# Routing four groups of the last expert layer inside the attention loop

## The edit

The last expert layer's groups become eight of 8 tiles, and its first four are routed inside the attention loop: statistics and roots when a sequence's output is final, then normalization, turning, router, top two, ranks and scatters at fixed steps of the loop. The router's tiles and semaphores move into an object that both phases use. Three of the attention's buffers shrink (the load of the first layer's results from two to one, the squares from 8 tiles to 2), the turned rows use the scan's input tile, and the routing's matrix products use the bank of the context (`psC`). The second layer skips its early routing. A row is normalized into one copy that serves its two scatters in turn, not two copies.

```diff
-        self.EARLY = 3
+        self.EARLY = early
...
-        yy = sb("yy", [P, 2, 2, TT, D])
+        yy = sb("yy", [P, 1, 2, TT, D])
...
-        sq = sb("sq", [P, TT, D])
+        sq = sb("sq", [P, 2, D])
...
+        fxn = sb("fxn", [P, 3 * TT, M.ROW])
...
         def sp_yy(sp, b):
-            if b >= 2:
-                sp.wait_ge(xc_done, b - 1)
+            if b >= 1:
+                sp.wait_ge(xc_done, b)
...
+                        if b >= 4:
+                            act.wait_ge(flogits_ready, min(M.EARLY, b - 3))
...
+            if pair >= 1:
+                act.wait_ge(sq_done, pair)
...
+        fxT = ema_in
+        logits, RT.bank = psC[:, 2 * TT * E:3 * TT * E], psC[:, 0:2 * TT * E]
+        NORM, TURN, LOGITS, EXP, TOP, RANKS, FIRST, SECOND, TABLE = 2, 3, 7, 8, 12, 15, 16, 19, 20
+        def routed(n):
+            for g in range(M.EARLY):
+                u = n - 2 * TT - TT * g
+                if 0 <= u <= TABLE + 2:
+                    yield g, u
+        def pool_froot(pool, b):
+            pool.wait_ge(fst_done, b + 1)
+            if b >= 1:
+                pool.wait_ge(froot_done, b)
+            nc.gpsimd.tensor_scalar(fvar[:, :], stats[:, b * TT:b * TT + TT, 1], LN_EPS, None, ALU.add).then_inc(fvar_done, 1)
+            pool.wait_ge(fvar_done, b + 1)
+            nc.gpsimd.tensor_tensor(frstd[:, b * TT:b * TT + TT], fvar[:, :], A["half"][:, :], ALU.pow).then_inc(froot_done, 1)
+        def fslot(g):
+            return g % 3 * TT
+        def dve_fnorm(dve, g, c):
+            if c == 0:
+                dve.wait_ge(froot_done, g + 1)
+                if g >= 3:
+                    dve.wait_ge(RT.scattered[g - 3], 16 * 2 * TT)
+                    dve.wait_ge(fT_ready, 2 * (g - 2))
+            for t in range(4 * c, 4 * c + 4):
+                i = nc.vector.tensor_scalar(fxn[:, fslot(g) + t, 0:D], X[:, g * TT + t, :], stats[:, g * TT + t, 0:1],
+                                            frstd[:, g * TT + t:g * TT + t + 1], ALU.subtract, ALU.mult)
+            i.then_inc(fnorm_done, 1)
+        def pe_fturn(pe, g, c, n):
+            pe.wait_ge(fnorm_done, 2 * g + c + 1)
+            pe.wait_ge(ct_done, (n - 1) // 2)
+            for t in range(4):
+                i = nc.tensor.transpose(psC[:, tile_cols(t)], fxn[:, fslot(g) + 4 * c + t, 0:D], ident[:, :])
+            i.then_inc(fT_ready, 1)
+        def act_fturn(act, g, c):
+            act.wait_ge(fT_ready, 2 * g + c + 1)
+            act.wait_ge(ema_done, min(BATCH, g + 4))
+            nc.scalar.activation(fxT[:, half(c)], psC[:, :], ACT.Copy).then_inc(fT_done, 1)
+        def pe_flogits(pe, g, n):
+            pe.wait_ge(fT_done, 2 * g + 2)
+            pe.wait_ge(ct_done, (n - 1) // 2)
+            for t in range(TT):
+                i = nc.tensor.matmul(logits[:, t * E:t * E + E], fxT[:, tile_cols(t)], const["wr"][:, :], start=True, stop=True)
+            i.then_inc(flogits_ready, 1)
+        def dve_flogits(dve, g):
+            dve.wait_ge(flogits_ready, g + 1)
+            if g >= 1:
+                dve.wait_ge(RT.ranks_ready, g)
+            nc.vector.tensor_copy(RT.flat(RT.lg, TT), logits).then_inc(flogits_done, 1)
+            dve.wait_ge(flogits_done, g + 1)
+        def act_fexp(act, g):
+            act.wait_ge(RT.shifted, g + 1)
+            nc.scalar.activation(RT.ex[:, 0:TT, :], RT.lg[:, 0:TT, :], ACT.Exp).then_inc(RT.exp_done, 1)
+        def pe_franks(pe, g, at):
+            n = TT * E
+            pe.wait_ge(RT.mask_done, g + 1)
+            pe.wait_ge(ct_done, (at - 1) // 2)
+            nc.tensor.matmul(RT.bank[:, 0:n], const["tri_r"][:, :], RT.mask[:, 0:n], start=True, stop=True)
+            nc.tensor.matmul(RT.bank[:, n:2 * n], const["ones_r"][:, :], RT.mask[:, 0:n], start=True, stop=True).then_inc(RT.ranks_ready, 1)
+        def dve_frow0(dve, g):
+            rows = fxn[:, fslot(g):fslot(g) + TT, :]
+            if g >= 1:
+                dve.wait_ge(frow1_done, g)
+            nc.vector.tensor_copy(rows[:, :, D + 1], const["ids"][:, 0, g * TT:g * TT + TT])
+            RT.dve_route(dve, g, 4, [rows[:, :, D], RT.share[:, 1, 0:TT]])
+            dve.sem_inc(frow0_done, 1)
+        def dve_frow1(dve, g):
+            rows = fxn[:, fslot(g):fslot(g) + TT, :]
+            dve.wait_ge(RT.scattered[g], 16 * TT)
+            nc.vector.tensor_copy(rows[:, :, D + 1], const["ids"][:, 1, g * TT:g * TT + TT])
+            nc.vector.tensor_copy(rows[:, :, D], RT.share[:, 1, 0:TT]).then_inc(frow1_done, 1)
+        def pool_fscatter(pool, g, r, h):
+            if h == 0:
+                if r == 0:
+                    pool.wait_ge(RT.slots_done, g + 1)
+                    pool.wait_ge(frow0_done, g + 1)
+                else:
+                    pool.wait_ge(frow1_done, g + 1)
+            for t in range(4 * h, 4 * h + 4):
+                pool.indirect_dma_start(persist["xsort"], bass.IndirectOffsetOnAxis(ap=RT.sidx[:, g * TT + t, r:r + 1], axis=0),
+                                        fxn[:, fslot(g) + t, :], None).then_inc(RT.scattered[g], 16)
+        def has_table(g):
+            return M.quota[g] > M.first_block(g)
+        def pe_routing(pe, n):
+            for g, u in routed(n):
+                if u in (TURN, TURN + 2):
+                    pe_fturn(pe, g, (u - TURN) // 2, n)
+                if u == LOGITS:
+                    pe_flogits(pe, g, n)
+                if u == RANKS:
+                    pe_franks(pe, g, n)
+        def psC_free(pe, n):
+            for g, u in routed(n):
+                if u in (TURN, TURN + 2):
+                    pe.wait_ge(fT_done, 2 * g + (u - TURN) // 2 + 1)
+                if u == LOGITS:
+                    pe.wait_ge(flogits_done, g + 1)
+                if u == RANKS:
+                    pe.wait_ge(RT.ranks_used, g + 1)
+        def act_routing(act, n):
+            for g, u in routed(n):
+                if u in (TURN, TURN + 2):
+                    act_fturn(act, g, (u - TURN) // 2)
+                if u == EXP:
+                    act_fexp(act, g)
+        def dve_routing(dve, n):
+            late = sorted(routed(n), reverse=True)
+            for g, u in late:
+                if u == LOGITS:
+                    dve_flogits(dve, g)
+            for g, u in late:
+                if u == RANKS:
+                    RT.dve_route(dve, g, 5)
+                    RT.dve_route(dve, g, 6)
+                if u == LOGITS:
+                    RT.dve_route(dve, g, 0)
+                if u in (NORM, NORM + 2):
+                    dve_fnorm(dve, g, (u - NORM) // 2)
+                if u == TOP:
+                    RT.dve_route(dve, g, 1)
+                    RT.dve_route(dve, g, 2)
+                if u == TOP + 1:
+                    RT.dve_route(dve, g, 3)
+                if u == TOP + 2:
+                    dve_frow0(dve, g)
+                if u == SECOND - 1:
+                    dve_frow1(dve, g)
+                if TABLE <= u <= TABLE + 2 and has_table(g):
+                    RT.dve_table(dve, g, u - TABLE)
+        def pool_routing(pool, n):
+            for g, u in routed(n):
+                if u in (FIRST, FIRST + 1):
+                    pool_fscatter(pool, g, 0, u - FIRST)
+                if u in (SECOND, SECOND + 1):
+                    pool_fscatter(pool, g, 1, u - SECOND)
...
                 if t % 2 == 0 and n >= 2:
+                    psC_free(pe, n - 1)
                     pe_pv(pe, n // 2 - 1)
...
+                pe_routing(pe, n)
...
                     act_ex(act, n + 2, 0)
                     act_ex(act, n + 2, 1)
+                act_routing(act, n)
...
-                if b >= 2 and t == 7:
+                if b >= 2 and t == 0:
                     dve_xst(dve, b - 2)
+                dve_routing(dve, n)
...
+                if b >= 2 and t == 0:
+                    pool_froot(pool, b - 2)
+                pool_routing(pool, n)
...
-            for g in range(M.EARLY):
+            for g in range(M.EARLY if first else 0):
...
-    M = Moe(T, D, E, F)
+    first = Moe(T, D, E, F, [16] + [8] * (TILES // 8 - 2), 3)
+    last = Moe(T, D, E, F, [8] * (TILES // 8), 4)
...
-            attention_phase(nc, persist, T, BATCH)
+            with nc.cleanup_on_exit():
+                attention_phase(nc, persist, T, BATCH, last, R)
         with nc.cleanup_on_exit():
-            moe_phase(nc, "ffn2_", persist, M, ins, False)
+            moe_phase(nc, "ffn2_", persist, last, R, ins, False)
```

More of the change, by code:

```diff
@@ L36, in __init__ @@
         self.SPLIT = 3 * F
-        sizes = [16] + [8] * ((self.TILES - 16) // 8)
         self.groups = []
@@ L49, in __init__ @@
         self.NB = self.quota[-1]
-        self.EARLY = 3
+        self.EARLY = early
         self.RING = 24
+        self.LONGEST = max(self.quota[g] - self.first_block(g) for g in range(len(sizes)))
         self.chunk0 = [at // 4 for at, _ in self.groups]
@@ L67, in moe_phase @@
+def moe_phase(nc, tag, persist, M, R, ins, first):
     T, D, E, F, FS = M.T, M.D, M.E, M.F, M.FS
```

(153 more changed lines are left out.)

276 lines of the change are left out of this document (181 added, 95 removed).

## What the kernel has to compute

```python
def expert_layer(x, Wr, Wg, Wu, Wd):                 # x: 8192 x 128
    scores = softmax(x @ Wr.T)                        # 8 experts
    k_scores, k_ids = top_k(scores, 2)
    k_w = k_scores / (k_scores.sum(-1) + eps)
    combine = (one_hot(k_ids, 8) * k_w[..., None]).sum(1)
    h = relu(x @ Wg[e].T) * (x @ Wu[e].T)             # for each expert e, 512 wide
    return sum over e of combine[:, e] * (h @ Wd[e].T)

x = x + 0.5 * expert_layer(layernorm(x))
x = x + attention(layernorm(x))                       # per sequence: two softmax maps, a scan, a bus over the mean
x = x + 0.5 * expert_layer(layernorm(x))
```

## Baseline

| what | value |
|---|---|
| time, median of 3 | 1755.02 us (1754.34 to 1755.73) |
| profiled execution | 1754.07 us, span 1752.0 us |
| PE busy | 1345.2 us, 77% |
| DVE busy | 1141.3 us, 65% |
| ACT busy | 972.5 us, 56% |
| POOL busy | 723.3 us, 41% |
| DMA | 232.04 MB |

### One profiled run, no edit

The page is one execution under the profiler, slowest core; times in us unless marked ns, Lnnn a source line. Parts: engine busy times, 40 slices in busy tenths (PEclk is TensorE's granted clock), DMA queues, the critical chain, the costliest instruction groups (busy, mean ns, idle before and its releaser), DMA issues. The chain is left out here.

```text
span 1752.0 us, 22321 instructions
## 1 busy us (share of the span) xinstructions
PE 1345.2 (77%) x6294; PEld 1028.2 (59%) x6294; DVE 1141.3 (65%) x2924; ACT 972.5 (56%) x1971; POOL 723.3 (41%) x700
## 2 busy tenths in 40 slices
PE   2169999899980678888888888874169999899950
PEld 2157777677760455665666666653157777677740
DVE  7858887566641567778767686756367887566632
ACT  3236666576751468668576675741036666576640
POOL 1764777544443121213122120012756777543444
PEclk9999999999995669889788888885589999999985
DMA  9766666766623000000000000000266666766629
GB/s 307 277 214 195 215 219 218 254 221 216 235 84 95 25 25 25 1 25 2 24 1 1 0 1 1 1 1 14 83 211 203 215 217 219 258 227 213 228 71 260
DMA packets 109418, 232.04 MB, mean 132 GB/s; under 512 B 15792, under 2 KB 65776, under 8 KB 98288
## 3 DMA queue, kind: packets, MB, share of 16 engines
q1 hardware_dynamic: 90176, 192.85, 34.4%
q0 software_dynamic: 18176, 37.52, 6.0%
q10 hardware_dynamic: 944, 0.25, 0.1%
HBM read 171.51 MB, written 59.06 MB: 132 GB/s over the span
## 5 line engine op out<-in xcount | busy, mean ns | idle before, releaser
L563 POOL DMA_INDIRECT ytok<-ffn_ysb,ffn_rowid x312 | 312.8, 1003 | 323.8 <-ACT ffn_ysb L310 244.5
L508 DVE TENSOR_TENSOR ffn_hl<-ffn_h,ffn_hh 128x512 fp32r<-128x512 f32 x312 | 215.9, 692 | 166.1 <-ACT ffn_hh L296 164.0
L296 ACT ACTIVATE ffn_hh<-ffn_h 128x512 fp32r<-128x512 f32 x312 | 197.2, 632 | 225.9 <-DVE ffn_h L503 223.5
L557 POOL DMA_INDIRECT xsort<-ffn_xnd,ffn_sidx x256 | 262.0, 1023 | 137.3 <-issue 77.1
L503 DVE TENSOR_TENSOR ffn_h<-ffn_rg,ffn_psU 128x512 f32<-128x512 f32 x312 | 212.8, 682 | 74.1 <-PE ffn_psU L174 58.0
L289 ACT ACTIVATE ffn_rg<-ffn_psG 128x512 f32<-128x512 f32 x312 | 184.4, 591 | 76.8 <-PE ffn_psG L174 75.9
L1261 DVE TENSOR_REDUCE at_nmax<-at_psE 128x1 f32<-128x1024 f32 x128 | 150.3, 1215 | 6.5 <-PE at_psE L1255 6.0
L1269 ACT ACTIVATE at_Ex<-at_psE,at_nmax 128x1024 f32<-128x1024 f32 x128 | 140.9, 1109 | 2.9 <-DVE at_nmax L1261 2.9
L172 PE MATMUL ffn_psG<-ffn_xsh,ffn_W 128*128 128x512 f32 x312 | 140.1, 449 | 0.0
L244 PE MATMUL ffn_psY<-ffn_hh,ffn_W 128*128 128x512 f32 x312 | 129.5, 415 | 13.6 <-ACT ffn_yTs L302 13.3
L173 PE MATMUL ffn_psG<-ffn_xsh,ffn_W 128*128 128x512 f32 x312 | 125.1, 401 | 0.0
(11 more groups left out here) (251 smaller groups left out, 2812.3 us busy)
## 6 DMA issues: line engine op xcount, KB each, us to landing
ffn_W<-wsplit SPq DMA_DIRECT2D x78, 1024.0 KB, 5.2
ffn_W<-wsplit SPq DMA_DIRECT2D x78, 512.0 KB, 3.8
ffn_xs<-xsort SPq DMA_DIRECT2D x78, 260.0 KB, 3.9
wsplit<-ffn_W SPq DMA_DIRECT2D x8, 1536.0 KB, 7.7
at_yy<-ytok SPq DMA_DIRECT2D x16, 512.0 KB, 5.5
ffn_ysb<-ytok SPq DMA_DIRECT2D x16, 512.0 KB, 6.6
ffn_ysb<-in_weights SPq DMA_DIRECT2D x8, 768.0 KB, 8.5
ytok<-ffn_ysb,ffn_rowid POOLq DMA_INDIRECT x312, 3.2
```

Source lines behind the costliest of these rows:

```text
L296: nc.scalar.activation(hh[:, i % 2, f, :], h[:, n % 2, :], ACT.Copy).then_inc(hh_done, 1)
L508: nc.vector.tensor_tensor(hl[:, i % 2, f, :], h[:, n % 2, :], hh[:, i % 2, f, :].bitcast(F32), ALU.subtract).then_inc(hl_done, 1)
L557: pool.indirect_dma_start(xsort, bass.IndirectOffsetOnAxis(ap=sidx[:, t, r:r + 1], axis=0), xnd[:, ring(t), r, :], None).then_inc(scattere ...
L563: pool.indirect_dma_start(ytok, bass.IndirectOffsetOnAxis(ap=rowid[:, i, c:c + 1], axis=0), ysb[:, i % YR, c, :], None).then_inc(sent[i % ...
```

## Forecast, written ahead of the run

The prediction took PE to be nearly the limit in attention, with room on DVE and POOL. It summed -84 (seam) + 16 (PE) + 22 (bubbles) + 4 (buffer, cleanup) = -42 us, so 1713 us, 8 times in 10 between 1690 and 1738.

## On the chip

The kernel now needs 0.74% more time.

The changed kernel takes 1769.98 us (1768.20 to 1772.49) against 1755.38 us of the kernel before, a ratio of 1.0074 (95% interval 1.0050 to 1.0099): slower by 14.6 us in the medians (whose plain quotient, 1.0083, lies in the same interval). The profiled execution has a span of 1766.5 us, against 1752.0 us.

The account below looks back on a forecast made before the run.

Parts of the forecast that it names:

- what the seam gives back: Between attention and the last expert layer's first gate: routing leaves the path, gate some 10 us after attention, 84 us less.
- 4 us for a smaller buffer and a cleanup: In the changed kernel, the single load buffer and a further cleanup add 4 us.
- DVE's chains of about 50 us: In the attention loop: four groups' routing on DVE, roughly 50 us, mostly fits its 25% of idle time.
- its added products, 16 us: In the attention loop: four groups give PE some 16 us, paid in full since PE is nearly the limit.
- 22 us for bubbles: In the attention loop: DVE's chains are placed in order and PE must wait before reusing the context bank; 22 us added.
- The other side that the prediction named: DVE's chains and ACT's and PE's waits all fall on the loop's cycle: attention 90 us longer, 1761 us; slower 0.05.

Follow-up runs that it names:

- hand-offs alone: Kernel before plus the change's products, ACT copies, one DVE copy each for logits and ranks, waits and cleanup, without chains or scatters: 1781.05 us against 1755.11.

## Afterwards

### Why the prediction was wrong

The attention loop works so: for each tile of queries DVE makes two coefficients from ACT's sums of exponentials, ACT scales with them and, behind that in its order, takes the next exponentials, and PE goes on from both. The change put the routing of four token groups at the end of DVE's and PE's work for a tile, and on ACT ahead of its projections for the next sequence. The first gate below is the first product of the last expert layer's first block.

The main cause of the slowdown is DVE's routing chains, which stand in DVE's order ahead of the next tile's coefficients. Given alone to the kernel before, on a dummy tile and with no work on any other engine, such chains lengthened the loop by 59.5 us and the kernel by 59.7 us (one run). They took 67.6 us of DVE, some 19 of them because ten instructions ran beside POOL's additions. The real loop grew by 93.9 us, the end of attention up to the first gate shrank by 78.0 us, and the kernel became 14.6 us slower.

- Nearly right: what the seam gives back. The prediction took 84 us off the path between attention and the first gate, with the gate some 10 us after attention; measured are 78.0 us less, with the gate 18.8 us after DVE's last statistics of attention. Its 4 us for a smaller buffer and a cleanup were not measured by themselves. The last expert layer's blocks went on at their old pace, 466.7 and 466.3 us from the first gate to the end.
- Wrong, and decisive: that DVE's chains of about 50 us would mostly fit into its 25% of idle time. In the part of the loop that was changed DVE was idle 103.9 of 409.2 us. But the idle time is waits at fixed places in its order (some 91 us in six kinds of wait: 20.4 us for the product of attention weights and values, the context product, and the rest for the preparation of the next sequence, such as 19.5 us for a sum). At the coefficients, where the added work is paid, DVE came late nearly always: in the kernel before it waited 1.4 us for ACT's sums, while ACT waited 71.2 us for the coefficients. What is added at the end of DVE's work for a tile finds next to no idle time there. DVE's busy time grew by 62.7 us and its idle time did not shrink; it grew by 30.9 us. The size of the chains was about right for instructions at their usual length: 17.8 us of the busy time came on top as nine instructions stretched while POOL added beside them, a cost that the prediction put at nothing.
- Wrong: that PE is nearly the limit and its added products, 16 us, would be paid in full. Dummies of them, 17.6 us of PE's time, cost 5 us alone (ratio 1.0026, 1.0009 to 1.0043), with PE busy 89 to 90 us of 100. A PE that is busy 88% of the loop had more room than a DVE that was busy 75%.
- Right in kind, and not far in size: 22 us for bubbles where engines wait for each other's part of the routing. The products, copies and waits alone, without the chains, cost 25.9 us (one run), the products' 5 us and a cleanup among them. But this was all that the prediction charged for the chains too. In the changed kernel DVE waits 13.9 us for the router's product, and 29.4 us, not 12.7, for projections that ACT makes only after it waited for PE's turned (transposed) tile.
- The other side that the prediction named, attention longer by 90 us and 1761 us in all, is nearly what came; it was given one chance in twenty. The wait of ACT for the coefficients stood in the trace of before and contradicted the reading of DVE's idle time.

That the order counts, and not the mere number of instructions, two more runs bear out. The dummy chains, placed behind the coefficients and the combination of the two maps, cost 29.9 us, not 59.7; up to 14 us of the difference are the chains' own length, 53.3 us there and not 67.6, as fewer of them ran beside POOL. And the changed kernel with its chains placed there, the logits and ranks still taken at the end of the tile, and ACT's copies placed behind its projections, took 1731.71 us, 0.9872 of the kernel before (0.9848 to 0.9897): the loop grew by 56.8 us, not 93.9. How much of that is the chains' place, and how much ACT's copies, was not measured apart. The place is not a cure by itself: with the reading of logits and ranks moved too, and ACT's copies where the change has them, the kernel took 1773.82 us. There the ranks, which lie in the same bank of PSUM (the memory that the matrix products are written to) as the context product, made PE wait 9.6 us for DVE; that is a part of the 42 us between these two runs, and the rest is not shown.

By the Trainium skill, page "Perfetto Trace Analysis", section "Identifying the Most-Contended Engine", occupancy is for VectorE also a fair measure of how close one is to roofline. For the room in a loop the busy share was no measure here: DVE at 75% took 67.6 us of added work at the end of its turn, and the loop grew by 59.5 us. The same page's section "Optimization Strategy" says to find the gaps of an engine and what ends them; here that agrees: the six kinds of wait that make up 91 of DVE's 103.9 idle us each end with a product of PE or an output of ACT.

Open: some 6 us of the loop's growth (93.9 less the 87.8 us of chains and hand-offs alone, if these add up). The 64 scatters on POOL, the smaller buffers and the earlier statistics were not tried by themselves. What the lower granted clock of PE cost (0.84 before, 0.78 after in the changed part of the loop) was not measured by itself. It fell without any added product too: with DVE's chains alone the same part of the loop shows 0.80. So a part of what is put down to the chains may be PE working more slowly while it waits more.

### What to carry to other kernels

Idle time of an engine is room only where its wait stands behind the place of the added work: look up the instruction that the loop's other engines wait for, and see whether its own engine ever waits there for its input. If it hardly ever does, expect work ahead of it to be paid nearly in full, whatever the busy share says (here 59.5 us for 67.6). Try side work directly ahead of a wait that exists anyway; here that took a part of the price away, not all of it. Then look at what the added work now runs beside: it may take longer itself. Taking results that free a shared buffer early, and the rest late, belonged to the order that gained here, but was not tried by itself.

### What the runs showed of the hardware

Short DVE instructions stretched when POOL worked on SBUF at the same time. An addition of 128x64 elements took 1.99 us, from 1025.18 to 1027.17, while POOL's addition ran from 1024.68 to 1027.03. The line of that instruction over the whole kernel (min/median/max ns):

```profile
L177 DVE TENSOR_TENSOR r_off<-r_off,r_base x15: 273/284/1995, 34.3 to 1471.4; 128x64 f32<-128x64 f32 x14, 128x128 f32<-128x128 f32 x1
```

In the part of the loop that was changed all 13 DVE instructions that took over 1.5 times their median and 0.3 us more than it ran beside an addition on POOL; nine of them were the routing's, 17.8 us more than at their medians. Four of these nine were among the 32 normalizations, which took 0.60 us in the mean, with a median of 0.34 us, some 8 us more in all. An addition that reads one of its inputs from PSUM took its usual 0.22 us at 1024.81, though the same POOL addition ran. By the Trainium skill, page "SBUF — State Buffer", section "Who interferes with whom", a DVE instruction with two inputs in SBUF contends with a GpSimd instruction that reads SBUF, and the later one blocks until the other ends; the trace agrees, with 1.99 us against a median of 0.28 us. With the chains placed later in DVE's order, and the logits and ranks taken as in the changed kernel, two instructions of the routing stretched, by 4.2 us. What these collisions cost the kernel in all was not tried.
